# A four-layer transformer kernel: the opening and the modulation tables laid out anew, zero fills on ScalarE

## The diff under test

- SyncE gives the semaphores their credit after seven transfers instead of before the first.
- The film weights come in two transfers. The first half (attention of layer 0) is multiplied at the start, the second half after block 0's `("k", 1)`.
- The other table parts follow in blocks 1 to 6, one after each block's `("k", 1)`, instead of all in block 7.
- The zero fills of `kx` and `vb` go from GpSimd's share to ScalarE, in five pieces after the stages up 3 to up 7 of the first MLP block. GpSimd then writes the ones into `vb`.
- The padding mask's tables, on ScalarE in both, go from the first to the last MLP block of layer 2 (up 2 to up 5).

```diff
-TABLE_AFTER = [("q", 0), ("k", 0), ("pv", 0), ("scores", 0), ("v", 0), ("v", 1)]
+TABLE_AFTER, TABLES = ("k", 1), 7
...
                         for s, k, off in orders[ph]:
                             stage_of(ph, s, k, i + off)
+                            if ph == 0 and (s, k) == TABLE_AFTER and i < TABLES:
+                                stage_of(0, "table", i, i)
...
-                        if ph == 0 and (s, k) in TABLE_AFTER:
-                            stage_of(0, "table", TABLE_AFTER.index((s, k)), blocks - 1)
...
         def _(sp):
-            for name in NAMES + RING:
-                sp.sem_inc(sem[name], CREDIT)
...
-            sp.dma_start(modw["film"][:, :], modw_src["film"]).then_inc(modw_loaded["film"], 16)
+            film, film_src = (w.rearrange("p (c n) -> p c n", c=DC) for w in (modw["film"][:, :], modw_src["film"]))
+            sp.dma_start(film[:, :, 0:512], film_src[:, :, 0:512]).then_inc(modw_loaded["film"], 16)
...
             sp.dma_start(wo[:, :, :], w0_down).then_inc(vo_loaded, 16)
+            for name in NAMES + RING:
+                sp.sem_inc(sem[name], CREDIT)
+            sp.dma_start(film[:, :, 512:1024], film_src[:, :, 512:1024]).then_inc(film2_loaded, 16)
             sp.dma_start(xres[:, TILES:tiles, :], x_src[:, TILES:tiles, :]).then_inc(x_rest_loaded, 16)
...
-            mod_product("film", cond, 0, 0, 8)
+            mod_product("film", cond, 0, 0, 4)
...
+            def zero_part(n):
+
+                if n < 4:
+                    dst = kx[:, n // 2, n % 2 * 4:n % 2 * 4 + 4, :, :].rearrange("p b r k -> p (b r k)")
+                else:
+                    dst = vb[:, :, :, :].rearrange("p t g w -> p (t g w)")
+                dst = dst.rearrange("p (n w) -> p n w", w=P)
+                nc.scalar.activation(dst, ident.unsqueeze(1).to_broadcast([P, dst.shape[1], P]), ACT.Copy,
+                                     scale=0.0).then_inc(zeroed, 1)
...
-                if PHASES[ph] == ("mlp", 2) and s == "up" and 3 <= k < 7 and is_first(b):
+                if kind == "mlp" and layer in (0, 2) and s == "up" and k >= 3 and is_first(b):
                     if k == 3:
+                        act.wait_ge(sem["x_done"], n_at("x_done", ph, 0, 1))
+                    zero_part(k - 3)
+                if PHASES[ph] == ("mlp", 2) and s == "up" and 2 <= k < 6 and isinstance(b, int) and b == blocks - 1:
+                    if k == 2:
                         act.wait_ge(mask_loaded, 16)
                         act.wait_ge(mask_made, 1)
-                        act.wait_ge(sem["x_done"], n_at("x_done", ph, 0, 1))
-                    mask_table(k - 3)
+                    mask_table(k - 2)
...
-            def prepare_attention():
-
-                nc.gpsimd.memset(kx[:, :, :, :, :], 0.0).then_inc(prepared, 1)
-                nc.gpsimd.memset(vb[:, :, :, :], 0.0).then_inc(prepared, 1)
...
+            def ones_of_values(ph):
+
+                pool.wait_ge(zeroed, 5 if ph == 1 else 10)
+                pool.wait_ge(w_ready, shares_before(ph + 1) + shares_of(ph + 1))
...
-                        if PHASES[ph + 1:ph + 2] in ([("attn", 1)], [("attn", 3)]):
-                            prepare_attention()
                     split_next(ph, b)
+                    if is_first(b) and ph in (1, 5):
+                        ones_of_values(ph)
```

More of the change, by code:

```diff
@@ L224, in build @@
         t1_ready = ctx.enter_context(nc.semaphore("t1_ready"))
+        film2_loaded = ctx.enter_context(nc.semaphore("film2_loaded"))
+        zeroed = ctx.enter_context(nc.semaphore("zeroed"))
         mask_made = ctx.enter_context(nc.semaphore("mask_made"))
@@ L390, in run_phases @@
                         stage_of(ph, s, k, off)
+                        if ph == 0 and (s, k) == TABLE_AFTER:
+                            stage_of(0, "table", 0, 0)
                 if before_loop:
@@ L417, in run_phases, with shares_of @@
                 stage_of(phases - 1, s, k, blocks - 1)
+        def shares_of(ph):
+            cols = (UP[PHASES[ph]] + DOWN[PHASES[ph]]) // blocks
+            return cols // part_of(ph, blocks)
         def shares_before(ph):
@@ L558, in table_part @@
                 if n == 0:
+                    pe.wait_ge(film2_loaded, 16)
+                    mod_product("film", cond, TABLE_BANKS[0], 4, 4)
+                elif n == 1:
+                    pe.wait_ge(mod_dve, 2)
                     pe.wait_ge(modw_loaded["t1"], 16)
                     mod_product("t1", cond, TABLE_BANKS[0], 0, 4)
-                elif n == 1:
+                elif n == 2:
                     pe.wait_ge(mod_act, 1)
@@ L564, in table_part @@
                     mod_product("mod2", cond_silu, TABLE_BANKS[1], 0, 8)
-                elif n == 2:
+                elif n == 3:
                     pe.wait_ge(t1_ready, 2)
@@ L568, in table_part @@
                     mod_product("t2", t1_h, TABLE_BANKS[0], 0, 8)
-                elif n == 3:
-                    pe.wait_ge(mod_dve, 2)
-                    mod_product("mod2", cond_silu, TABLE_BANKS[1], 8, 4)
                 elif n == 4:
                     pe.wait_ge(mod_dve, 3)
+                    mod_product("mod2", cond_silu, TABLE_BANKS[1], 8, 4)
+                elif n == 5:
+                    pe.wait_ge(mod_dve, 4)
                     pe.wait_ge(modw_loaded["mod3"], 16)
@@ L576, in table_part @@
                 else:
-                    pe.wait_ge(mod_dve, 4)
+                    pe.wait_ge(mod_dve, 5)
                     mod_product("mod3", cond_silu, TABLE_BANKS[1], 8, 4)
@@ L635, in stage_of @@
                     if ph == 1:
-                        pe.wait_ge(mod_dve, 6)
+                        pe.wait_ge(mod_dve, 7)
                 if is_first(b) and (s, k) in (("probs_t", 0), ("pv", 0), ("down", 0)):
@@ L818, in table_part @@
             def table_part(n):
-                if n == 0:
+                if n == 1:
                     nc.scalar.activation(cond_silu[:, :, :], cond[:, :, :], ACT.Silu).then_inc(mod_act, 1)
-                    act.wait_ge(mod_mm, 2)
+                    act.wait_ge(mod_mm, 3)
                     for kc in range(DC):
@@ L839, in stage_of @@
                     table_part(k)
-                if PHASES[ph] == ("mlp", 2) and s == "up" and 3 <= k < 7 and is_first(b):
+                if kind == "mlp" and layer in (0, 2) and s == "up" and k >= 3 and is_first(b):
                     if k == 3:
+                        act.wait_ge(sem["x_done"], n_at("x_done", ph, 0, 1))
+                    zero_part(k - 3)
+                if PHASES[ph] == ("mlp", 2) and s == "up" and 2 <= k < 6 and isinstance(b, int) and b == blocks - 1:
+                    if k == 2:
                         act.wait_ge(mask_loaded, 16)
                         act.wait_ge(mask_made, 1)
-                        act.wait_ge(sem["x_done"], n_at("x_done", ph, 0, 1))
-                    mask_table(k - 3)
+                    mask_table(k - 2)
                 if is_first(b) and (s, k) == ("k_out", 0):
-                    act.wait_ge(prepared, 4 if layer == 1 else 8)
+                    act.wait_ge(zeroed, 5 if layer == 1 else 10)
+                if is_first(b) and (s, k) == ("v_out", 0):
+                    act.wait_ge(prepared, 2 if layer == 1 else 4)
                 if s == "q" and ph == 0 and k == 0 and is_first(b):
@@ L1035, in layer0_table @@
                 dve.wait_ge(mod_mm, 1)
-                mod_bias(psum[:, 0, 0:full], 0, 8)
+                mod_bias(psum[:, 0, 0:4 * batch], 0, 4)
                 dve.wait_ge(mod_dve, 1)
-                for ph, norm in ((0, 0), (1, 2)):
-                    mod_scale(MOD[PHASES[ph]][0], norm)
-                dve.wait_ge(consts_ready, 2 + 4)
+                mod_scale(MOD[PHASES[0]][0], 0)
+                dve.wait_ge(consts_ready, 2 + 2)
                 dve.sem_inc(sem["x_done"], 1)
@@ L1067, in table_part @@
                 dve.wait_ge(mod_mm, n + 2)
-                if n == 1:
+                if n == 0:
+                    mod_bias(first, 4, 4)
+                elif n == 2:
                     mod_bias(second, 16, 8)
-                elif n == 2:
+                elif n == 3:
                     mod_bias(first, 8, 8)
-                elif n == 3:
+                elif n == 4:
                     mod_bias(second, 24, 4)
-                elif n == 4:
+                elif n == 5:
                     mod_bias(first, 28, 8)
@@ L1077, in table_part @@
                     mod_bias(second, 36, 4)
-                    dve.wait_ge(mod_dve, 6)
-                    for ph, norm in ((2, 4), (3, 6), (4, None), (5, None), (6, None), (7, None)):
+                    dve.wait_ge(mod_dve, 7)
+                    for ph, norm in ((1, 2), (2, 4), (3, 6), (4, None), (5, None), (6, None), (7, None)):
                         mod_scale(MOD[PHASES[ph]][0], norm)
-                    dve.wait_ge(consts_ready, 6 + 12)
+                    dve.wait_ge(consts_ready, 4 + 14)
             def stage_of(ph, s, k, b):
```

(14 more changed lines are left out.)

## The computation

```python
# layer 0 (layers 1 to 3 likewise, with heads, rotation, gates and a padding mask)
ss = cond @ film_w + film_b                  # the "film" table: scale and shift
scale, shift = jnp.split(ss, 2, axis=-1)
h = rmsnorm(x, norm_w) * (1.0 + scale[:, None, :]) + shift[:, None, :]
Q, K, V = h @ q_w + q_b, h @ k_w + k_b, h @ v_w + v_b
x = x + (softmax(Q @ K.T / 16) @ V) @ proj_w + proj_b
h = film(rmsnorm(x, norm2_w), cond, film2_w, film2_b)
x = x + gelu(h @ mlp_w1 + mlp_b1) @ mlp_w2 + mlp_b2
# layer 1: tp = swiglu(cond @ w_t1 + b_t1) @ w_t2 + b_t2   (tables t1, t2)
# layers 2, 3: mod = silu(cond) @ W_mod + b_mod            (tables mod2, mod3)
```

## Baseline

| what | us |
|---|---|
| median of 3 executions (2126.7 to 2130.39) | 2126.88 |
| the profiled execution | 2127.41 |
| its span | 2125.6 |
| TensorE busy (94%) | 2000.4 |
| VectorE busy (60%) | 1282.2 |
| ScalarE busy (48%) | 1018.8 |
| GpSimd busy (21%) | 444.4 |
| rest of x (3,584 KB): issued at 7.53, issue to landing | 18.6 |
| TensorE's idle time before the last probabilities of layer 0's attention, to 153.04 | 4.16 |
| granted TensorE clock, mean of the run | 0.99 |

### Profiler output for the unedited kernel

The page is one execution under the profiler, slowest core; times in us unless marked ns, Lnnn a source line. Parts: engine busy times, 40 slices in busy tenths (PEclk is TensorE's granted clock), DMA queues, the critical chain, the costliest instruction groups (busy, mean ns, idle before and its releaser), DMA issues.

```text
span 2125.6 us, 44539 instructions
## 1 busy us (share of the span) xinstructions
PE 2000.4 (94%) x15460; PEld 1638.3 (77%) x15460; DVE 1282.2 (60%) x2473; ACT 1018.8 (48%) x1645; POOL 444.4 (21%) x413
## 2 busy tenths in 40 slices
PE   7999999888899999999999989998999999998998
PEld 6887887677777888877777767776888778787887
DVE  5856564666675656545554445455666777775664
ACT  3434555665653333334444444445444555554444
POOL 3632113353530101011111111112011212210000
PEclk9999999999999999999999999999999999999999
DMA  6000000111110000000000000000000000000000
GB/s 223 21 15 8 7 7 31 41 42 39 42 38 11 21 10 20 10 11 7 2 5 7 6 6 1 5 4 13 5 5 10 11 5 10 10 0 7 23 20 30
DMA packets 23543, 42.06 MB, mean 20 GB/s; under 512 B 2322, under 2 KB 13074, under 8 KB 22930
## 3 DMA queue, kind: packets, MB, share of 16 engines
q1 hardware_dynamic: 23442, 40.65, 5.8%
HBM read 28.06 MB, written 4.19 MB: 15 GB/s over the span
## 4 chain that ended last, share of the span: by engine, by line
PE 77%; DVE 10%; issue 6%; ACT 4%; POOL 1%; DMA 0%; DVEq 0%; ACTq 0%; SPq 0%; POOLq 0%
PE psum L607 20%; PE psum L609 19%; PE psum L608 19%; PE psum L702 3%; PE psum L649 3%; PE psum L715 3%; PE psum L734 2%; PE psum L800 2%; PE psum L748 2%; DVE xn L1119 1%; PE psum L691 1%; DVE h_lo L1140 1%; PE psum L542 1%; DVE pb L1189 1%; DVE mx L1186 1%
## 5 line engine op out<-in xcount | busy, mean ns | idle before, releaser
L607 PE MATMUL psum<-h_hi,w_lo 128*128 128x512 f32 x1056 | 435.0, 412 | 19.8 <-DVE h_lo L1140 14.0
L609 PE MATMUL psum<-h_hi,w_hi 128*128 128x512 f32 x1056 | 415.6, 394 | 0.0
L608 PE MATMUL psum<-h_lo,w_hi 128*128 128x512 f32 x1056 | 414.9, 393 | 0.0
L1241 DVE TENSOR_TENSOR hid_lo<-hid,hid_hi 128x512 fp32r<-128x512 f32 x256 | 193.6, 757 | 263.6 <-ACT hid_hi L993 263.6
L993 ACT ACTIVATE hid_hi<-hid 128x512 fp32r<-128x512 f32 x256 | 161.8, 632 | 220.3 <-PE psum L609 131.1
L607 PEld LDWEIGHTS psum<-h_hi,w_lo 128*128 128x128 f32 x1056 | 200.2, 190 | 68.0 <-issue 19.7
L1323 POOL TENSOR_TENSOR rstd<-ms,half_t 128x4 f32<-128x4 f32 x64 | 65.3, 1020 | 892.4 <-DVE ms L1114 484.1
L609 PEld LDWEIGHTS psum<-h_hi,w_hi 128*128 128x128 f32 x1056 | 199.9, 189 | 44.1
L608 PEld LDWEIGHTS psum<-h_lo,w_hi 128*128 128x128 f32 x1056 | 200.6, 190 | 35.0
L1186 DVE TENSOR_REDUCE mx<-psum 128x8 f32<-128x512 f32 x192 | 132.1, 688 | 145.2 <-PE psum L691 116.3
L988 ACT ACTIVATE hid<-psum,vec 128x512 f32<-128x512 f32 x192 | 131.9, 687 | 177.9 <-PE psum L609 164.8
(11 more groups left out here) (144 smaller groups left out, 3649.2 us busy)
## 6 DMA issues: line engine op xcount, KB each, us to landing
swapped<-rows SPq DMA_DIRECT2D x64, 128.0 KB, 2.0
stage<-in_w_dram SPq DMA_DIRECT2D x24, 256.0 KB, 2.7
stage<-in_w_dram SPq DMA_DIRECT2D x8, 512.0 KB, 3.6
out_dram<-xres SPq DMA_DIRECT2D x8, 512.0 KB, 2.9
xres<-in_x_dram SPq DMA_DIRECT2D x1, 3584.0 KB, 18.6
modw_mod<-in_modw_dram SPq DMA_DIRECT2D x2, 1536.0 KB, 13.7
stage<-in_w_dram SPq DMA_DIRECT2D x8, 384.0 KB, 3.3
stage<-in_w_dram SPq DMA_DIRECT2D x8, 192.0 KB, 2.4
```

The source lines that it names most:

```text
L607: nc.tensor.matmul(dst, s_lo, m_hi, start=start and j == 0, stop=False)
L608: nc.tensor.matmul(dst, s_hi, m_lo, start=False, stop=False)
L609: ins = nc.tensor.matmul(dst, s_hi, m_hi, start=False, stop=stop and j == len(pairs) - 1)
L1241: nc.vector.tensor_tensor(hid_lo[:, slot, :], hid32[:, slot, :], hid_hi[:, slot, :].bitcast(F32), ALU.subtract).then_inc(sem["hid"], 1)
```

## Timing with the edit

Run time stayed within half a per cent, down by 0.37%.

| | before | after |
|---|---|---|
| median of 10 executions, us | 2126.43 (2123.52 to 2130.39) | 2118.14 (2116.28 to 2121.74) |
| ratio, 95% interval | | 0.9963 [0.9954, 0.9972] |
| profiled execution, us | 2127.41 | 2118.41 |
| its span, us | 2125.6 | 2116.6 |
| TensorE busy, us | 2000.4 | 1995.6 |

The changed kernel is 8.3 us faster by the medians (6.0 to 9.8 by the interval), and 9.0 us shorter in the two profiled spans. About 15 us were forecast.

What follows compares the result with a forecast made beforehand. TensorE sets the pace nearly everywhere, so only its idle time and the half clock after it can be won. 5 + 10.5 + 0.7 - 1, about 15 us, gives 2112 us, 2106 to 2119 in 8 of 10 cases.

Steps and rivals of the forecast that it cites:

- Opening: Layer 0's start: earlier transfers and half a first table start block 1's statistics at 22.8, not 27.78; 5 us won.
- Zero fills: First MLP blocks, layers 0 and 2: fills on ScalarE remove TensorE's waits for xn and the half clock; 10.5 us won.
- Tables: Layer 0's attention: table parts, 16.8 us of TensorE, cost the same in blocks 1 to 6 as at block 7's end.
- The last wait: End of layer 0's attention: the 4.16 us wait for the last probabilities shrinks by perhaps 0.7 us.
- The side costs: Two ScalarE table loads in block 1, and mask tables in layer 2's last MLP block: 1 us lost together.

## Looking back

### Why the prediction was right or wrong

**The direction and the range held; a collision was missed that took back nearly half.** The forecast was 2112 us, 2106 to 2119, and 2118.14 was measured, near the upper end. Two losses that weren't foreseen, the collision and a smaller gain from the fills, were in part made good by 2.8 us from the middle blocks that weren't foreseen either. Less these 2.8 us the time would have been about 2121, outside the range (an estimate); to that extent it is luck that it held.

**The cause of the gain.** Two things carry it. Moving GpSimd's zero fills away from VectorE's normalization is worth 5.5 us with that part and the mask tables alone moved in the kernel before (2.3 to 8.5 by the interval, 7.4 by spans), and the earlier transfers with half a first table bring TensorE's work on block 1 forward by 6.0 us (33.54 to 27.56). The second is read from the traces: the opening was not run alone, nor were its two parts told apart. Spreading the tables won 2.8 us in the middle blocks. From these, the end of layer 0's attention took back 6.7 us (8.8 us ahead at the transposes of block 7, 2.15 in the first products of the MLP), which is why 8.3 and not 15 us came out.

**Opening, forecast 5 us: the step right, the size not steady.** The step was that block 1 can't start before the rest of x has landed, 3.3 us earlier, at 22.8. Its statistics started at 22.90, released by that transfer. That TensorE's half of the table would start the sooner by both the earlier issue and the smaller transfer held too (8.12 instead of 12.93), and block 0's transposes came 8.8 us earlier, where some 9 were forecast. The gain was 6.0 us in this execution. In a second one of the same kernel it was 4.1 by the transposes of block 3 (60.68 instead of 58.83). There TensorE waited 1.77 us for block 1's xn and then ran at a granted clock of 0.51 for 3 us; in the first it waited 1.00 and the clock stayed at 1.00. Of the four other traces with this opening, three have such a stretch behind waits of 1.68 to 2.65 us, and one, behind 2.07, has none. The forecast put nothing for it. And of two kernels on one chip that differ by little more than the opening, the one with it was faster by only 1.1 us in the medians, though 5.6 us ahead in its trace at block 3.

**Zero fills, forecast 10.5 us: the mechanism right, the term too large.** The step was that GpSimd's memsets stretch VectorE's four operations that write xn, the normalized x, to 6.59 us, that TensorE waits 2.9 us for them in two MLPs, and that half a clock follows. All of this went away: xn took 2.23 us, with no wait, and with the fills alone moved the clock behind layer 2's transposes was 1.00 instead of 0.56. What was not subtracted is the room on ScalarE. It was called sufficient from its busy share, but a 2.01 us fill just ahead of an activation that TensorE waits for is followed by 1.18 us of idle time, once in each of the two MLPs. That makes 2.4 us. The term measured 5.5 us by the medians with the fills and mask tables alone moved (2.3 to 8.5), and in the traces of the whole change 2.9 us in layer 0's MLP (from 2.15 to 5.0 us ahead) and 4.2 in layer 2's (from 7.9 to 12.1); what else is missing from 10.5 is not settled.

**Tables, forecast neutral: wrong in both directions, and the step that failed.** The prediction said that the parts cost the same in blocks 1 to 6 as in block 7. In the middle blocks they cost less: from block 3 to block 7 11.2 us of products added only 8.4 us. Of the 2.8 us won, 1.23 had been idle time of TensorE; where the rest comes from is not shown. In block 7 their absence cost more. The first parts there had kept VectorE waiting until GpSimd was done with the probabilities, the weights of the MLP and the bias. Without them xn started at 131.98 us, with 5.37 us of GpSimd work beside it, and took 5.43 us instead of 1.13. It is the same collision that the change removes in the MLPs. TensorE waited 3.80 us and then ran at a granted clock of 0.58 for 4 us. With only GpSimd's share and bias put behind xn, the wait was 0.28 us and the time 2111.78 us, beside 2118.71 for the changed kernel on the same chip. That is 6.9 us, beside a forecast missed by 6.7. So this collision is shown as the main cause of the shortfall: in two traces the wait is gone with GpSimd's work, and on that chip the time too. On the first chip, where the changed kernel wasn't run, the same edit was 9.6 us below the kernel before, which by itself doesn't tell it from the 8.3 of the change.

**The last wait, forecast 0.7 us shorter: right for the wait, but nothing was won.** The wait for the last probabilities of layer 0's attention went from 4.16 to 3.70 us. But a longer stretch of half clock came behind it (0.50 from 150 to 153 and 0.66 from 153 to 156 us, against 0.50 and 0.66 over 2 us each before), about 0.8 us more. Why the stretch is longer is not settled: behind a wait of the same 3.70 us it was as long in three other executions, and short in the one with only GpSimd's bias moved.

**The side costs, forecast 1 us: right in size.** The exponential's table is loaded again in block 1 (1.28 us on ScalarE), and TensorE waits 0.99 us at 52.03. With the mask tables in the last MLP block of layer 2, the wait ahead of the first product behind that MLP is 1.85 us, where it was 1.55; the 0.41 us of idle time behind it, at 1650.85, stood there before too (0.41 at 1660.27).

**The lock.** Beside GpSimd's memsets of 3.52 and 1.91 us, the first xn operation of the kernel before stood for 5.43 us, where one takes 0.34 alone; beside operations of 1.04, 0.67, 1.27 and 2.39 us, single ones took 1.13, 0.69, 1.42 and 2.42. So each ended within 0.2 us of GpSimd's. The Trainium skill, page "SBUF — State Buffer", section "Who interferes with whom", says that VectorE and GpSimd share a port pair, that tensor_scalar can enter the modes that need it when its operands meet the conditions, and that the one that comes second "fully blocks". The traces agree with the blocking; which mode the operation ran in they don't show. The same page has ScalarE waiting on nobody; the traces agree as far as they go, as ScalarE's fills of `kx` took 1.04 us both beside the xn operations and away from them.

This timeline of the kernel before shows the single operation:

```profile
170.74 5.43 DVE L1119 TENSOR_SCALAR xn<-xres,rstd 128x256 f32<-128x256 f32 x1 [0.28 <-POOL rstd L1323]
```

### What to carry to other kernels

Filler work on the bottleneck engine can also be what keeps two other engines apart: before moving it, look at what will run beside what once it is gone. Between VectorE and GpSimd, compare single operations with and without the neighbour. Room on an engine is read from the gap ahead of the operation that others wait for, not from its busy share. Here the four fills of 1.04 us made TensorE wait nowhere, the one of 2.01 us did; that a fill in smaller pieces would be free was not tried.

### What was not expected of the hardware

- GpSimd's memset, which reads no tile, holds VectorE's tensor_scalar as fully as its other operations do: one operation of 0.34 us stood for 5.43.
- Behind TensorE's idle times the granted clock falls to 0.50 or not, and for longer or shorter, among executions of one kernel: after the same 3.80 us of waiting, the changed kernel had a mean of 0.60 from 139 to 142 us in one execution, back at 1.00 from 142, and 0.50 and 0.61 (142 to 145) in another. The ten executions of the changed kernel spread over 5.5 us, the 26 of the kernel before on one chip over 12.7, so differences of a few us need the trace to be told apart. With only GpSimd's bias moved, the shortest execution (2100.90 us) had a mean granted clock of 0.995 and the longest (2118.37) 0.991; that the clock makes all of the spread is argued, not shown.
